# Low parts of weight panels five to nine: from VectorE to GpSimd, and two panels split one attention unit sooner

## The chip, the cores and the metric

One Trainium2 chip, all 8 of its cores, each with four of the 32 batch images and no exchange between cores. The metric is device microseconds of the slowest core, the median of the runs shown. Engine names are the profile's: PE is TensorE (matmul), DVE VectorE, ACT ScalarE, POOL GpSimd, SP SyncE, which here issues most of the DMAs.

## The reference, cut to what matters

A state-space token layer makes 128 tokens of 1024 values for each image (prelude, not touched here). Then one transformer block follows, in fp32 accuracy:

```
h = concat(cls_tok, tokens)                       # 129 rows per image, 1024 wide
q, k, v = layernorm(h) @ wq.T, @ wk.T, @ wv.T     # 32 heads of 32, 8 key/value heads
q, k = rope(q), rope(k)
attn = softmax(mask(q k^T / sqrt(32)))            # the first 128 keys are always allowed, causal
h = h + (attn @ v) @ wo.T
h = h + layernorm(h) @ W_q.T                      # W_q = sum_k alphas[k] * bases[k]
```

## The kernel before

**Weights.** The weights are cut into fourteen panels of 256 output columns (1 MB each): 0 values, 1 keys, 2 to 5 queries, 6 to 9 output projection, 10 to 13 the feed-forward weights that the prelude makes. A matmul needs fp32 accuracy from a reduced format, so each panel is split: ACT copies it rounded (the high part, step `("split", n)`, line 1111, one 128x2048 instruction), and another engine subtracts that from the panel (the low part, step `("low", n)`). Each product is then three matmuls per block of 128 rows (`three`, line 1307): high by high, high by low, low by high. For n in `VECTOR_SPLITS` (line 753) the low part is one DVE instruction of 128x2048 (line 1230); for the others it is four POOL instructions of 128x512 (line 1053). Before, panels 2 to 8 were DVE's and 9 to 13 POOL's.

**Buffers.** A panel lands in one of two stage buffers (`stage[n % 2]`). SP (line 1004) issues the load of panel n when the low part of panel n-2 is done (`split_low`) and, for n from 8, when POOL's `sums` of panel n-2 is done. The split parts lie in a ring of places (`place_of`): panel 8 takes the place of panel 4, panel 9 that of panel 5, and ACT waits until the last product with the old panel is done. The semaphores `split_high` and `split_low` count in panel order.

**Order.** `schedule()` writes one list of steps, and every engine goes through that list in order and does its own part of each step. So a step's place in the list sets what is queued behind it on each engine. Attention runs in eight units (an image and half of the heads), three stages deep. For unit u the steps are, with what each engine does:

- `sc`: PE scores into four banks (line 1405, waits for the rotated queries `roped`), DVE adds the mask (line 1253) and takes the row extremes (line 1257)
- `ex`: ACT exponentials of a quarter (line 1139)
- `on`: DVE sum and reciprocal (lines 1263, 1265); `rb`: POOL spreads the reciprocal over 512 columns (line 1080); `a`: PE transposes that (line 1424, waits for `spread`); `ac`: ACT copies it out (line 1121)
- `t`: PE transposes a quarter of the probabilities into the single bank pT (line 1416), ACT copies it out (line 1151), and the next transpose waits for that copy
- `pv`: PE product with the values (line 1433, waits for `ac` and the four copies); `am`: DVE divides (line 1269); `al`: ACT high part (line 1128); `tl`: DVE low part (line 1241)

`fill` puts other work in the slot `(u, j)`, j being the quarter of the previous unit that is turned there: the query products `("q", n)` (PE, then DVE lines 1204 and 1205, then two POOL instructions, lines 1091 and 1094), the output products `("o", panel, image, half)` (PE, then DVE line 1296), `("oc", n)` and `("sums", n)` for the class token (PE line 1379; POOL, three instructions, line 1069), the splits and low parts, and the second layer norm (`ms`, `m`, `y`; POOL's power is line 1043).

Of the kernel before, what the change touches and what calls it, by code (L numbers as in the profile page):

```python
# [44 lines left out]
V_PANEL, K_PANEL, Q_PANEL, O_PANEL, F_PANEL = 0, 1, 2, 6, 10  # L45
# [704 lines left out]

KEY_PARTS = (slice(0, 2), slice(2, 4))
CLS = NB
VECTOR_SPLITS = range(F_PANEL - 1)

STATS = {"ns": "n", "ms": "m"}
ITEMS = ("x", "cv", "cvt", "ck", "ckt", "v", "k", "q", "o", "oc", "y", "f", "fc")
# [2 lines left out]
def schedule():  # L759

    x = lambda tile: [("x", tile, 0), ("x", tile, 1)]  # L770
    y = lambda tile: [("y", tile, 0), ("y", tile, 1)]
    o = lambda b, half, *panels: [("o", p, b, half) for p in panels]
    s = [("ns", 2), ("n", 2), ("ns", 3), ("ck",), ("kp", 0), ("n", 3)] + x(2) + [("kp", 1)] + x(3) + [("split", 2)]
    s += [("cv",), ("ckt",), ("cvt",), ("low", 2), ("k", 0), ("split", 3), ("k", 1), ("q", 0), ("low", 3), ("q", 1)]
    s += [("split", 4), ("q", 2), ("low", 4), ("q", 3), ("v", 0), ("v", 1)]

    fill = {
        (0, 0): [("v", 2), ("sums", 6)], (0, 1): [("v", 3), ("split", 5)], (0, 2): [("low", 5), ("q", 4)],
        (1, 0): [("split", 6)], (1, 1): [("low", 6), ("q", 5)], (1, 2): [("split", 7), ("sums", 7), ("q", 6)], (1, 3): [("low", 7)],
        (2, 1): [("q", 7)], (2, 2): [("split", 8), ("oc", 0), ("sums", 8)], (2, 3): [("oc", 1)],  # L780
        (3, 0): o(0, 0, 0) + [("low", 8)], (3, 1): o(0, 0, 1), (3, 2): [("split", 9), ("oc", 2)],
        (3, 3): o(0, 0, 2) + [("low", 9), ("sums", 9)],
        (4, 0): o(0, 0, 3), (4, 1): o(1, 0, 0, 1), (4, 2): [("oc", 3)] + o(1, 0, 2) + [("ms", CLS)], (4, 3): o(1, 0, 3) + [("m", CLS)],
        (5, 0): y(CLS)[:1] + o(2, 0, 0), (5, 1): o(2, 0, 1), (5, 2): y(CLS)[1:] + o(2, 0, 2), (5, 3): o(2, 0, 3),
        (6, 0): o(0, 1, 0), (6, 1): o(0, 1, 1), (6, 2): o(0, 1, 2), (6, 3): o(0, 1, 3) + [("ms", 0)],
        (7, 0): o(1, 1, 0) + [("m", 0)], (7, 1): o(1, 1, 1), (7, 2): o(1, 1, 2) + y(0)[:1], (7, 3): o(1, 1, 3) + [("ms", 1)],
        (8, 0): y(0)[1:] + o(2, 1, 0) + [("m", 1)], (8, 1): o(2, 1, 1) + [("split", 10), ("low", 10)] + y(1)[:1],
        (8, 2): o(2, 1, 2) + y(1)[1:], (8, 3): o(2, 1, 3) + [("ms", 2)] + o(3, 0, 0),
    }
    first_exponentials = {  # L790
        (0, 0): (0,), (0, 1): (1,), (0, 2): (2,), (0, 3): (3,), (1, 0): (), (1, 1): (0, 1), (1, 2): (2, 3), (1, 3): (),
        (2, 0): (), (2, 1): (0, 1), (2, 2): (2,), (2, 3): (3,), (3, 0): (),
    }
    for u in range(UNITS + 1):
        for j in range(4):
            quarter = 4 * u + j - 1
            exponentials = [("ex", quarter // 4, quarter % 4)] if 0 <= quarter < 4 * UNITS else []
            if u < FIRST_UNITS or (u == FIRST_UNITS and j == 0):
                exponentials = [("ex", u, k) for k in first_exponentials[u, j]]
            turns = [("t", u - 1, j)] if u >= 1 else []  # L800
            late = 1 if u == 2 else 0
            if u < FIRST_UNITS:
                s += [("sc", u, k) for k in range(4)] if j == 0 else []
                s += turns + (exponentials if j < 3 else [])
            else:
                if u < UNITS:
                    s += {0: [("sc", u, 0), ("sc", u, 1)], 1: [], 2: [("sc", u, 3)], 3: []}[j]
                s += exponentials + turns if j == 0 else turns + (exponentials if j < 3 else [])
            if u >= 2 and j == 0:
                s += [("pv", u - 2)]  # L810
            if u >= 2 and j == 1:
                s += [("am", u - 2)]
            if u >= 1 and j == 1:
                s += [("on", u - 1), ("rb", u - 1)]
            if FIRST_UNITS <= u < UNITS and j == 1:
                s += [("sc", u, 2)]
            if u >= 2 and j == 1 + late:
                s += [("al", u - 2)]
            if u >= 2 and j == 2 + late:
                s += [("tl", u - 2)]  # L820
            if u >= 1 and j == 3:
                s += [("a", u - 1), ("ac", u - 1)]
            if j == 3:
                s += exponentials
            s += fill.get((u, j), [])
    last = UNITS - 1
    s += [("pv", last), ("m", 2)] + o(3, 0, 1) + [("am", last), ("al", last)] + o(3, 0, 2) + [("tl", last)]
    s += y(2)[:1] + o(3, 0, 3) + y(2)[1:]
    s += o(3, 1, 0) + [("split", 11), ("low", 11)] + o(3, 1, 1) + o(3, 1, 2) + o(3, 1, 3) + [("ms", 3)]
    s += [("f", 0, 0), ("m", 3), ("split", 12), ("f", 0, 1), ("low", 12), ("f", 0, 2), ("y", 3, 0), ("split", 13), ("f", 1, 0), ("y", 3, 1)]  # L830
    s += [("f", 1, 1), ("low", 13), ("fc",), ("f", 0, 3), ("f", 1, 2), ("f", 1, 3)]
    s += [("f", p, b) for p in range(2, 4) for b in range(NB)]
    return s
# [35 lines left out]
def transformer(nc, mem, io, block):  # L869

    SEQ = schedule()
    ITEM = {}
    for step in SEQ:
# [11 lines left out]
    with ExitStack() as ctx:  # L885
# [144 lines left out]
        def _(pool):  # L1030
# [6 lines left out]
            for step in SEQ:  # L1037
                kind = step[0]
                if kind in STATS:
# [4 lines left out]
                                            ALU.pow).then_inc(rstd_ready, 1)  # L1044
                if kind == "low" and step[1] not in VECTOR_SPLITS:
                    n = step[1]
                    pool.wait_ge(split_high, n + 1)

                    if n - 1 in VECTOR_SPLITS:
                        pool.wait_ge(split_low, n)  # L1050
# [103 lines left out]
        def _(dve):  # L1154
# [29 lines left out]
            def norm(step):  # L1184
                kind, tile = step
                i = NORMS[step]
                src = xn[tile - 2] if kind == "n" else xc if tile == CLS else x[:, tile]
                rows = norm_rows(kind, tile)

                earlier = [s for s, k in NORMS.items() if k == i - 2]  # L1190
                if earlier:
                    dve.wait_ge(item_ready, ITEM[("x" if earlier[0][0] == "n" else "y", earlier[0][1], 1)] + 1)
                dve.wait_ge(rstd_ready, i + 1)
                V_.tensor_scalar(xn[i % 2][rows, :], src[rows], mv[i % 2][rows, 0:1], rstd[i % 2][rows, :], ALU.subtract,
                                 ALU.mult).then_inc(xn_ready, 1)
# [16 lines left out]
            for step in SEQ:  # L1212
# [7 lines left out]
                elif kind in ("n", "m"):  # L1220
                    norm(step)
                elif kind == "low" and step[1] in VECTOR_SPLITS:
                    panel = step[1]
# [3 lines left out]

                    if panel - 1 not in VECTOR_SPLITS:
                        dve.wait_ge(split_low, panel)
# [280 lines left out]
```

## Time and profile before

| | us |
|---|---|
| median of 3 runs (lowest, highest) | 323.22 (322.58, 323.30) |
| the profiled execution, its own time | 322.1 |
| its span on the slowest core (core 6) | 320.3 |
| spans of the 8 cores | 316.9 to 320.3 |
| PE busy on core 6 | 267.4 (83%) |
| DVE, ACT, POOL busy on core 6 | 204.5, 163.9, 157.1 |

The span runs from the first to the last instruction; 1.8 us of the profiled execution lie around it. Times below are us from the start of core 6's span. Attention begins at about 137 and ends at about 258; the feed-forward layer follows.

### The profile page before, as it was taken

The numbers are of one execution on the slowest core, as the hardware profiler recorded it, in microseconds if no ns is written. First come the engines' busy times: TensorE is split into PE (matmuls) and PEld (weight loads), VectorE is DVE, ScalarE is ACT, GpSimd is POOL, SyncE is SP. The second block draws the span as 40 slices with busy tenths as digits, with TensorE's granted clock in tenths as the row PEclk, the third lists the DMA queues.
The fourth block names the chain that finished last, engine by engine and source line by source line (L and its number), as shares of the span: only waits on it lengthen the run. The fifth ranks groups of instructions, "written<-read, shape, count | busy, mean of one in ns | idle before, by whom it ended". The sixth has DMA issues, their size and how long they took to land.

```text
span 320.3 us, 7667 instructions; the slowest of 8 cores (316.9 to 320.3 us)
## 1 busy us (share of the span) xinstructions
PE 267.4 (83%) x3084; PEld 241.5 (75%) x3084; DVE 204.5 (64%) x371; ACT 163.9 (51%) x446; POOL 157.1 (49%) x129
## 2 busy tenths in 40 slices
PE   0447347759699999999999886999999899999996
PEld 0446347658699988997867665877977789999996
DVE  3899978789655744376958693896897575421111
ACT  3989724375816040047866894878888624210000
POOL 3659999999720475831594819110010616760000
PEclk9967757987789999999999997999999999999999
DMA  6965999664583582303023030300000030511111
GB/s 178 344 233 199 309 299 308 183 198 115 121 220 124 137 274 117 133 0 128 18 121 131 0 134 1 133 2 0 3 1 2 0 133 2 180 38 49 35 49 51
DMA packets 17203, 37.66 MB, mean 118 GB/s; under 512 B 9840, under 2 KB 12432, under 8 KB 13840
## 3 DMA queue, kind: packets, MB, share of 16 engines
q1 hardware_dynamic: 15872, 28.76, 29.3%
q0 software_dynamic: 1152, 8.39, 7.9%
q8 instruction: 25, 0.41, 0.6%
q14 instruction: 10, 0.08, 0.1%
q10 hardware_dynamic: 144, 0.02, 0.0%
HBM read 24.57 MB, written 8.40 MB: 103 GB/s over the span
## 4 chain that ended last, share of the span: by engine, by line
PE 67%; DVE 7%; POOL 7%; issue 7%; ACT 6%; DMA 4%; SPq 0%; DVEq 0%; ACTq 0%; POOLq 0%
PE pI L1311 34%; PE pS L1311 16%; PE pT L1416 4%; PE pW L719 4%; PE pO L1433 2%; DMA p_delta<-in_delta 2%; PE pS L1405 2%; ACT pr L1139 2%; POOL work L416 2%; DMA wfs<-x_tok 2%; PE pW L699 2%; POOL C L387 1%; ACT pt L1151 1%; PE pI L1345 1%; POOL work L417 1%
## 5 line engine op out<-in xcount | busy, mean ns | idle before, releaser
L1139 ACT ACTIVATE pr<-pr,top 128x128 f32<-128x128 f32 x128 | 49.5, 393 | 22.9 <-DVE top L1257 22.9
L1311 PE MATMUL pI<-w,th 128*128 128x256 f32 x208 | 40.4, 294 | 4.2 <-issue 2.9
L699 PE MATMUL pW<-pick,base 128*128 128x32 bf16 x768 | 21.2, 183 | 22.8 <-POOL pick L368 16.8
L719 PE MATMUL pW<-work 128*64 128x64 f32 x512 | 24.8, 269 | 16.3 <-DVE work L685 10.0
L699 PEld LDWEIGHTS pW<-pick,base 128*128 128x128 bf16 x768 | 20.5, 100 | 23.3 <-POOL pick L368 16.9
L1311 PEld LDWEIGHTS pI<-w,th 128*128 128x128 f32 x208 | 33.1, 196 | 6.3 <-issue 4.2
L1296 DVE TENSOR_TENSOR x<-pI,x 128x256 f32<-128x256 f32 x37 | 15.5, 420 | 34.3 <-PE pI L1311 34.1
L719 PEld LDWEIGHTS pW<-work 128*64 128x64 f32 x512 | 22.7, 181 | 18.1 <-issue 15.1
L1091 POOL TENSOR_TENSOR rs<-rs,rope 128x512 f32<-128x512 f32 x10 | 16.8, 1676 | 33.3 <-DVE rs L1205 20.8
L1151 ACT ACTIVATE pt<-pT 128x512 f32<-128x512 f32 x32 | 18.9, 591 | 22.5 <-PE pT L1416 19.2
L1311 PE MATMUL pI<-w,tl 128*128 128x256 f32 x104 | 29.9, 287 | 0.0
L1311 PE MATMUL pI<-wh,th 128*128 128x256 f32 x96 | 28.2, 294 | 0.0
L1311 PE MATMUL pI<-wh,tl 128*128 128x256 f32 x96 | 27.2, 283 | 0.0
L1311 PE MATMUL pI<-wl,th 128*128 128x256 f32 x96 | 27.1, 283 | 0.0
L1139 ACT ACTIVATION_READ_ACCUMULATOR pr<-pr,top 128x1 f32 x128 | 24.6, 192 | 0.0
L1080 POOL COPY last_tokens<-rec 128x512 f32<-128x512 f32 x8 | 6.8, 853 | 34.1 <-DVE rec L1265 34.1
L1416 PE MATMUL pT<-ident,pr 128*128 128x128 f32 x128 | 20.0, 280 | 3.7 <-ACT pt L1151 3.6
L1253 DVE TENSOR_TENSOR pr<-pS,mask 128x512 f32<-128x512 f32 x32 | 21.6, 674 | 2.1 <-PE pS L1405 2.1
L1257 DVE TENSOR_REDUCE top<-pr 128x4 f32<-128x516 f32 x32 | 22.1, 691 | 1.1
L416 POOL TENSOR_TENSOR work<-C,phase 128x512 f32<-128x512 f32 x16 | 20.7, 1296 | 1.7 <-PE pW L719 1.5
L1311 PE MATMUL pI<-th,w 128*128 128x512 f32 x64 | 20.8, 397 | 0.0
L1311 PEld LDWEIGHTS pI<-w,tl 128*128 128x128 f32 x104 | 20.4, 196 | 0.0
(243 smaller groups left out, 770.9 us busy)
## 6 DMA issues: line engine op xcount, KB each, us to landing
stage<-in_panels SPq DMA_DIRECT2D x10, 1024.0 KB, 6.0
base<-in_bases POOLq DMA_DIRECT2D x8, 1024.0 KB, 9.0
wf<-wfs SPq DMA_DIRECT2D x4, 1024.0 KB, 6.5
stage<-wf SPq DMA_DIRECT2D x4, 1024.0 KB, 5.2
x<-x_tok SPq DMA_DIRECT2D x4, 512.0 KB, 10.8
out_tokens<-x SPq DMA_DIRECT2D x16, 128.0 KB, 1.9
x_tok<-xk SPq DMA_DIRECT2D x10, 128.0 KB, 3.8
wfs<-x_tok SPq DMA_DIRECT2D x2, 512.0 KB, 4.8
```

The source lines that it names most:

```text
L416: G_.tensor_tensor(b_view(B2[i % DEEP]), *b_product(C2, D2, i), ALU.mult).then_inc(b2_ready, 1)
L699: last = nc.tensor.matmul(pW[n % 2 if n < LATE else 1][:, i, OB * b:OB * (b + 1)], base[n % NBASE][:, b, P * i:P * (i + 1)], pick[:, NPART ...
L719: last = nc.tensor.matmul(pK[i % 2][64 * r:64 * r + NB * NA, q * NBT:(q + 1) * NBT], G[u][:, h * NB * NA:(h + 1) * NB * NA], b[u][:, h * N ...
L1080: nc.gpsimd.tensor_copy(recb.rearrange("p (m j d) -> p m j d", m=4, j=4), rec[u % 2][:].rearrange("p (j m) -> p m j", m=4).unsqueeze(3) .b ...
L1091: nc.gpsimd.tensor_tensor(both(rs[r % 2][:]), both(rs[r % 2][:]), sin, ALU.mult).then_inc(sin_done, 1)
L1139: last = nc.scalar.activation(v, v, ACT.Exp, scale=-1.0, bias=top[par][:, 4 * j + m:4 * j + m + 1], accum_out=sums[par][:, 4 * j + m:4 * j ...
L1151: nc.scalar.activation(pt[j][:], pT[:], ACT.Copy).then_inc(pt_copied, 1)
L1253: V_.tensor_tensor(v, four(pS[j]), mask[:].unsqueeze(1).broadcast_to([P, 4, T]), ALU.add).then_inc(masked, 1)
L1257: V_.tensor_reduce(tops(top[par], j), with_zero(pr[par], j), AX.X, ALU.min).then_inc(top_ready, 1)
L1296: V_.tensor_tensor(res, bank[:, 0:PW], res, ALU.add).then_inc(item_taken, 1)
L1311: last = nc.tensor.matmul(out, lhs(a, i), rhs(b, i), start=(i == blocks.start and k == 0), stop=(i == blocks.stop - 1 and k == 2))
L1416: last = nc.tensor.transpose(pT[:, m * T:(m + 1) * T], pr[u % 2][:, c:c + T], ident[:])
```

## The change

The low parts of panels 5, 6, 7 and 8 become four POOL instructions each (panel 9's already were). The splits of panels 8 and 9 move forward in the list by half a unit and by a unit; `sums` 8 and 9, `low` 8 and 9, `oc` 0 move with them. The product of panel 9 with image 0 comes after those of panels 6 and 7 with image 1. Split and low part of panel 10 move from slot (8, 1) to the end of slot (8, 2), behind the second half of image 1's layer norm `y`.

```diff
-VECTOR_SPLITS = range(F_PANEL - 1)
+VECTOR_SPLITS = range(Q_PANEL + 3)
...
-        (2, 1): [("q", 7)], (2, 2): [("split", 8), ("oc", 0), ("sums", 8)], (2, 3): [("oc", 1)],
-        (3, 0): o(0, 0, 0) + [("low", 8)], (3, 1): o(0, 0, 1), (3, 2): [("split", 9), ("oc", 2)],
-        (3, 3): o(0, 0, 2) + [("low", 9), ("sums", 9)],
-        (4, 0): o(0, 0, 3), (4, 1): o(1, 0, 0, 1), (4, 2): [("oc", 3)] + o(1, 0, 2) + [("ms", CLS)], (4, 3): o(1, 0, 3) + [("m", CLS)],
+        (2, 0): [("oc", 0), ("split", 8)], (2, 1): [("q", 7), ("sums", 8)], (2, 2): [("low", 8), ("split", 9)], (2, 3): [("oc", 1)],
+        (3, 0): o(0, 0, 0) + [("low", 9)], (3, 1): o(0, 0, 1) + [("sums", 9)], (3, 2): [("oc", 2)],
+        (3, 3): o(0, 0, 2),
+        (4, 0): o(1, 0, 0), (4, 1): o(1, 0, 1) + o(0, 0, 3), (4, 2): [("oc", 3)] + o(1, 0, 2) + [("ms", CLS)], (4, 3): o(1, 0, 3) + [("m", CLS)],
...
-        (8, 0): y(0)[1:] + o(2, 1, 0) + [("m", 1)], (8, 1): o(2, 1, 1) + [("split", 10), ("low", 10)] + y(1)[:1],
-        (8, 2): o(2, 1, 2) + y(1)[1:], (8, 3): o(2, 1, 3) + [("ms", 2)] + o(3, 0, 0),
+        (8, 0): y(0)[1:] + o(2, 1, 0) + [("m", 1)], (8, 1): o(2, 1, 1) + y(1)[:1],
+        (8, 2): o(2, 1, 2) + y(1)[1:] + [("split", 10), ("low", 10)], (8, 3): o(2, 1, 3) + [("ms", 2)] + o(3, 0, 0),
```

In the diff `o(b, half, panels)` gives image, half, then panel (0 to 3 for panels 6 to 9).

## Rows read from the trace of the kernel before

**Rows 1.** The page, part 1: busy time and share of the span of each engine.

```profile
PE 267.4 (83%) x3084; PEld 241.5 (75%) x3084; DVE 204.5 (64%) x371; ACT 163.9 (51%) x446; POOL 157.1 (49%) x129
```

**Rows 2.** Waits of PE between 136 and 262: total, times, longest (core 6).

```profile
PE pI L1311 <- issue: 2.9, 1, 2.9
PE pI L1345 <- DVE tl L1244: 1.4, 1, 1.4
```

**Rows 3.** The chain that ended last, from 193 to 261: start, duration, what.

```profile
193.38 2.90 issue
196.28 2.90 PE pI L1311 x12
...
261.04 0.44 PE pI L1345 x4
```

**Rows 4.** Busy times by stretch, core 6; the number before the DMA share is the granted clock.

```profile
181.00:193.40 12.40, 10.80 (x108) 8.00 (x100) 10.98 (x19) 10.46 (x37) 4.61 (x5) 1.00 0.23 87
...
196.30:199.20 2.90, 2.90 (x14) 2.90 (x15) 0.00 (x0) 0.00 (x0) 2.74 (x3) 0.50 0.00 0
```

**Rows 5.** The same view for all cores; core 2, the three us after its stall.

```profile
197.00:200.00 3.00, 3.00 (x27) 3.00 (x26) 2.93 (x6) 2.75 (x10) 2.51 (x3) 1.00 0.00 0
```

**Rows 6.** Timeline of POOL: start, duration, line, instruction, count, idle before it.

```profile
135.03 1.29 POOL L1069 TENSOR_TENSOR wsum<-stage 128x512 f32<-128x512 f32 x1
136.40 2.66 POOL L1069 TENSOR_TENSOR wsum<-wsum,stage 128x512 f32<-128x512 f32 x2
150.83 1.27 POOL L1091 TENSOR_TENSOR rs<-rs,rope 128x512 f32<-128x512 f32 x1 [11.77 <-DVE rs L1205]
152.18 1.30 POOL L1094 TENSOR_TENSOR QT<-QT,rs 128x512 f32<-128x512 f32 x1
156.44 2.54 POOL L1080 COPY last_tokens<-rec 128x512 f32<-128x512 f32 x1 [2.96 <-DVE rec L1265]
...
178.44 1.72 POOL L1069 TENSOR_TENSOR wsum<-stage 128x512 f32<-128x512 f32 x1
...
186.99 0.61 POOL L1080 COPY last_tokens<-rec 128x512 f32<-128x512 f32 x1 [4.09 <-DVE rec L1265]
191.22 4.96 POOL L1053 TENSOR_TENSOR w<-stage,w 128x512 fp32r<-128x512 f32 x4 [3.62 <-ACT w L1111]
```

**Rows 7.** Timeline of DVE: the low parts of panels 5 and 7, and a `tl`.

```profile
145.78 2.29 DVE L1230 TENSOR_TENSOR w<-stage,w 128x2048 fp32r<-128x2048 f32 x1 [1.59 <-ACT w L1111]
...
165.13 2.27 DVE L1230 TENSOR_TENSOR wl<-stage,wh 128x2048 fp32r<-128x2048 f32 x1
...
177.65 1.38 DVE L1241 SCALAR_TENSOR_TENSOR tl<-ob,vcol,th 128x512 fp32r<-128x512 f32 x1 [1.38 <-ACT th L1128]
```

**Rows 8.** Timeline of ACT: copies from pT, and the split of panel 8.

```profile
167.53 0.60 ACT L1151 ACTIVATE pt<-pT 128x512 f32<-128x512 f32 x1 [2.13 <-PE pO L1433]
...
177.52 1.90 ACT L1111 ACTIVATE w<-stage 128x2048 fp32r<-128x2048 f32 x1
179.33 0.58 ACT L1151 ACTIVATE pt<-pT 128x512 f32<-128x512 f32 x1
```

**Rows 9.** Timeline of PE: scores of unit 3, turn 2 of unit 2, transpose of its reciprocals.

```profile
178.54 1.17 PE L1405 MATMUL pS<-KT,QT 32*128 32x128 f32 x32 [0.71 <-POOL QT L1094]
...
187.94 0.63 PE L1416 MATMUL pT<-ident,pr 128*128 128x128 f32 x4 [1.36 <-ACT pt L1151]
188.40 0.60 PE L1424 MATMUL pO<-ident,last_tokens 128*128 128x128 f32 x4
```

**Rows 10.** DMAs into the stage buffers between 140 and 275, issue to landing.

```profile
DMA to landing us min/median/max: 4.7/4.8/6.1
```

**Rows 11.** Timelines of ACT, then of POOL, around panel 10's split.

```profile
249.42 1.90 ACT L1111 ACTIVATE after_queries<-stage 128x2048 fp32r<-128x2048 f32 x1
```

```profile
251.40 5.46 POOL L1053 TENSOR_TENSOR after_queries<-stage,after_queries 128x512 fp32r<-128x512 f32 x4 [1.60 <-ACT after_queries L1111]
257.84 0.55 POOL L1043 TENSOR_TENSOR rstd<-mv,minus_half 128x1 f32<-128x1 f32 x1 [0.98 <-DVE mv L1182]
```

## The prediction

> **What bounds the kernel now.** I read the busy shares first: PE is busy for 83% of the span, every other engine for under two thirds [rows 1]. Work taken off DVE is therefore worth only the PE idle time that it ends. The waits of PE say where that is: one wait of 2.9 us without a named releaser, and one of 1.4 us for a `tl` write [rows 2]. The chain puts the first at 193.38 [rows 3]. In the list, PE stands there before the product of panel 9 with image 0, which needs the low part of panel 9, and POOL's four pieces of it run from 191.22 to 196.18 [rows 6]. The product that follows then takes 2.90 us for 12 matmuls [rows 3], at a granted clock of 0.50, which is 1.2 of 2.4 GHz, after the 2.9 us without matmuls [rows 4]; at the full clock it is half of that, so the fall cost 1.45 us. Core 2 kept its full clock at the same place [rows 5], so this part varies between cores. A third loss is 1.36 us at 187.94, where the copy out of pT was late [rows 9]: DVE had been in the low part of panel 8, so `am` and with it ACT's `al` came late. What can be won is thus 2.9 + 1.45 + 1.36 us here and 1.4 us at panel 10.
>
> **Durations for what moves.** A low part is 2.27 us on DVE (panel 7's) [rows 7] and 4.96 us in four pieces on POOL [rows 6]. Four panels move: DVE loses 9.1 us, POOL gains 19.8 us. The other POOL steps here: a rotation 2.65 us (150.83 to 153.48), a `sums` 4.0 us (135.03 to 139.06), an `rb` copy 0.6 us when nothing is in its way [rows 6].
>
> **Panel 5.** DVE's old low part began at 145.78, behind ACT's split [rows 7], so POOL now works from there to 150.8, just when the rotation of query product 4 began at 150.83 [rows 6]. POOL was idle in between for 11.77 us. Cost nothing; that idle time was the cover.
>
> **Panels 6 and 7.** From `rb` of unit 0 at 156.44 on, POOL has no idle time any more. Its program is then: `rb` 0.6, low 6 5.0, rotation 2.6, `sums` 7 4.0, rotation 2.6, low 7 5.0. I take 4.9 for a low part inside a queue, since the next instruction starts before the last piece ends. Low 6 ends at 162.0, low 7 at 176.1. PE's products with these panels come after 181, so they aren't late. Two things are. `rb` of unit 1 comes behind low 7 and ends at 176.7, some tenths after PE, which has nothing else to do there, could use it. The rotation of query product 7 follows and ends at 179.3 to 180.0, where before the scores of unit 3 could start at 178.54 [rows 9]: 0.8 to 1.5 us. On DVE two low parts are gone, so the masks of unit 2 start 1.5 us sooner, but PE was not waiting for them.
>
> **Split 8 and `oc` 0.** Panel 8 is loaded when low 6 is done, 162.0, plus about 4.8 us [rows 10]: 166.8. ACT gets to the split after the copy at 167.53 [rows 8], so it does not wait. It delays the copy of the next turn by 1 us, behind which PE has a 5.5 us query product: nothing. `oc` 0 (1.0 us of PE) goes into a PE gap of 0.87 us at 167.4: a gain of under 1 us, which is spent in the next waits.
>
> **Split 9.** This is a new wait. The load of panel 9 needs low 7, now at 176.1, and lands at 180.9 [rows 10]. ACT reaches the split at about 177.8, so it stands for 3 us, and then splits to 182.8. Behind it on ACT is the copy of turn 3 of unit 1, at 179.33 before [rows 8], now at 182.8: 3.5 us late. PE's next turn waits for that copy, then `pv`, the products and all the exponentials. From that copy to PE's transpose of the reciprocals (`a` of unit 2, 188.40 [rows 9]) was 9.07 us with 1.36 of waiting, which the empty DVE saves: 7.7 us. So PE would get to that transpose at 190.5, or 192.0 if the gap before (about 2.5 us behind another of 1.9 us) lowers the clock.
>
> **Low 8, low 9 and `rb` of unit 2.** This decides. In the new list `low` 8 and `low` 9 both stand ahead of `rb` of unit 2 on POOL. From 176.1: `rb` 0.6, rotation 2.6, `sums` 8 4.0, low 8 4.9, low 9 4.9, `rb` 0.6, which ends at 193.7. DVE's `tl` has two SBUF inputs, and beside it a POOL instruction grew from 1.29 to 1.72 us [rows 6, 7]; two of these fall on the POOL queue, 0.43 each: 194.6. Bounds: 193.7 with none, and 195.7 if every such DVE instruction, the small ones of `on` too, costs its whole length. I take 194.6, since the measured 0.43 is the nearest row. The old copy began at 186.99, set free by DVE's `on` [rows 6]; `on` is some 1 us later now, at about 188, so POOL's queue alone sets it. PE waits there, in `a` of unit 2, 6.3 us later than at 188.40. From that transpose to the end of `pv` was 4.98 us (188.40 to 193.38 [rows 3, 9]), 4.75 without its short wait for a copy, which ACT will have made early. Then comes the product with panel 6 in place of that with panel 9, 1.63 us with its start: 194.7 + 4.75 + 1.63 = 201.1. Before, this point was 196.28 + 2.90 = 199.18 [rows 3]. **+1.9 us.** The wait for low 9 is gone, since it is done at about 194 and its product is asked for at about 204 because of the swap; a wait for `rb` stands in its place, a few steps earlier in the list. From there on PE's work and order are the same, `sums` 9 ends at 199 ahead of `oc` 3, and the banks still alternate.
>
> On one thing the Trainium skill would shift this sum: "SBUF — State Buffer", section "SBUF: two separate sides", says that VectorE with two SBUF inputs and GpSimd hold their shared port pair for a whole instruction, and that whichever begins first blocks the other. The 2.54 us copy beside the old DVE low part (0.61 us alone) agrees [rows 6]. By that rule each `tl` would cost POOL its full 0.74 us, and the step would be +2.5 instead of +1.9 us.
>
> **Panel 10.** ACT's split leaves its place ahead of the high part of `y`, and PE's 1.4 us wait [rows 2] goes. But the split now starts at about 252.4, so POOL's pieces run from 254.3 to 259.3, and the power of the next norm, in POOL's list behind them, comes at 259.3 to 259.8, in place of 257.84 [rows 11]. DVE's norm takes it to 260.7. PE wants it for `y` of image 2, at 261.04 before [rows 3], at 259.6 without the wait. So the gap moves from 251 to 259, and what stays is **-0.1 us** (between -1.4, if POOL were faster, and +0.3).
>
> **Sum.** +1.9 - 0.1 = +1.8 us. The profiled execution took 322.1 us, 1.1 below the median of the runs, so it would take 323.9, and the median goes from 323.22 to 325.0.
>
> **The rivals.**
> - *The clock falls again.* The new stall before `a` of unit 2 is 2 to 4 us long. If the slowest core's clock falls behind it, as at 196.3 [rows 4] and unlike core 2 [rows 5], another 1.45 us comes on top: +3.2, 326.5. For it: a stall of 2.9 us did this. Against: the one of 1.36 us did not (1.00 over 181.0 to 193.4) [rows 4], and the first new stall may shorten the second. Chance 0.25.
> - *Faster: ACT's wait for panel 9 decides, not POOL.* If POOL's queue reaches `rb` of unit 2 before PE does, PE comes to `a` at 190.5 to 192.0 in place of 192.8, the point from which the time is as before (199.18 - 4.75 - 1.63). That is -2.3 to -0.8, with ACT's delayed exponentials about -1.3: 321.9. It needs POOL 1 to 2 us shorter over a queue of 38 us. Chance 0.17.
> - *Faster: nothing takes the wait's place.* POOL's and ACT's queues both hold, and 2.9 + 1.45 us come back: -4.4, 318.9. Against it are the ends of low 7 and low 9 worked out above. Chance 0.08.
> - *Slower still.* The load of panel 9 takes the 6.1 us of the longest one [rows 10] and both clock falls count, some +5: 328. Chance 0.05.
>
> **How the numbers follow.** My forecast, +1.8, has 0.45; its own spread of the unknowns is +0.3 to +2.8. About 0.2% (0.65 us) is what a measurement of this kernel can tell from none. Slower by more: 0.25 + 0.05 + 0.36 of the 0.45, about 0.65. Faster: 0.08 + 0.14 = 0.22. Within: 0.13. The range holds forecast, first rival and most of the second: 321.4 to 327.0, with 0.08 below it, 0.05 above it and some of the edges outside.
>
> **What would show it.** In the profile after: POOL without idle time from 156 to 194; low 9 ending at 193 to 195 and the third `rb` copy right behind it; ACT idle for 3 us for a DMA before the split at 181; PE idle before L1405 and L1416 between 178 and 184, and idle again before the L1424 transpose at 194 to 195, with no 2.9 us wait behind `pv` of unit 2; DVE's L1230 down from seven to three; a wait of about 1.2 us before the transposes of `y` of image 2. I am wrong if `rb` of unit 2 is over by 192, or if POOL's pieces take clearly less than 1.24 us each, or if PE does not wait for it.

## The result, and the profile after

The changed kernel takes 325.25 us, the median of 20 runs, against 323.20 us for the kernel before in the same runs: a ratio of 1.0066, with a 95% interval from 1.0048 to 1.0084. It is slower by some 2 us. All ratios leave out the executions in which one half of the chip ran at a lower clock and took some per cent longer (here one of the 20, at 348.88 us). The profiled execution took 326.16 us; its slowest core is now core 2, with a span of 324.4 us.

The waits of PE between 136 and 266, on that core (total, times, longest):

```profile
PE pT L1416 <- ACT pt L1151: 4.7, 4, 2.6
PE pO L1424 <- POOL last_tokens L1080: 2.4, 2, 1.8
PE pI L1345 <- DVE xn L1194: 1.3, 1, 1.3
PE pS L1405 <- POOL QT L1094: 1.3, 1, 1.3
```

The wait of 2.9 us of [rows 2] is gone and so is the one for a `tl`. In their place stand four: for ACT's copy of turn 3 of unit 1 (2.6), for the spread of unit 2 (1.8), for the rotation of query product 7 (1.3), and for the norm of image 2 (1.3).

POOL's timeline shows the queue that the forecast added up:

```profile
157.40 0.61 POOL L1080 COPY last_tokens<-rec 128x512 f32<-128x512 f32 x1 [2.96 <-DVE rec L1265]
157.97 5.04 POOL L1053 TENSOR_TENSOR wl<-stage,wh 128x512 fp32r<-128x512 f32 x4
...
172.17 5.03 POOL L1053 TENSOR_TENSOR wl<-stage,wh 128x512 fp32r<-128x512 f32 x4
177.12 0.63 POOL L1080 COPY last_tokens<-rec 128x512 f32<-128x512 f32 x1
177.69 1.29 POOL L1091 TENSOR_TENSOR rs<-rs,rope 128x512 f32<-128x512 f32 x1
179.06 1.59 POOL L1094 TENSOR_TENSOR QT<-QT,rs 128x512 f32<-128x512 f32 x1
...
184.53 9.95 POOL L1053 TENSOR_TENSOR w<-stage,w 128x512 fp32r<-128x512 f32 x8
194.43 1.07 POOL L1080 COPY last_tokens<-rec 128x512 f32<-128x512 f32 x1
195.47 1.27 POOL L1069 TENSOR_TENSOR wsum<-stage 128x512 f32<-128x512 f32 x1
```

No row from the copy at 157.40 to `sums` 9 at 195.47 carries idle time. The eight pieces at 184.53 are panels 8 and 9, and unit 2's spread comes behind them; in [rows 6] the same copy began at 186.99. The copy at 157.40 is 0.61 us long, where the DVE low part beside it had made it 2.54 us [rows 6].

ACT in the same stretch, its exponentials left out:

```profile
168.98 1.91 ACT L1111 ACTIVATE w<-stage 128x2048 fp32r<-128x2048 f32 x1
...
181.91 1.91 ACT L1111 ACTIVATE w<-stage 128x2048 fp32r<-128x2048 f32 x1 [3.34 <-DMA stage<-in_panels]
183.73 0.58 ACT L1151 ACTIVATE pt<-pT 128x512 f32<-128x512 f32 x1
```

The split of panel 8 does not wait; that of panel 9 stands 3.34 us for the load (3.3 to 4.5 over the eight cores), and the copy behind it is the one at 179.33 in [rows 8]. PE's timeline:

```profile
180.70 1.17 PE L1405 MATMUL pS<-KT,QT 32*128 32x128 f32 x32 [1.26 <-POOL QT L1094]
184.45 0.63 PE L1416 MATMUL pT<-ident,pr 128*128 128x128 f32 x4 [2.58 <-ACT pt L1151]
185.01 1.76 PE L1433 MATMUL pO<-pt,V 128*32 128x512 f32 x8
...
193.10 0.63 PE L1416 MATMUL pT<-ident,pr 128*128 128x128 f32 x4 [0.56 <-ACT pt L1151]
195.56 1.11 PE L1424 MATMUL pO<-ident,last_tokens 128*128 128x128 f32 x4 [1.82 <-POOL last_tokens L1080]
```

`pv` takes 1.76 us behind the first stall (1.07 where it stands at 167.29 in the same timeline), and the four transposes 1.11 us (0.60 in [rows 9]) behind the second. Busy times by stretch give the clock in the column before the DMA share:

```profile
184.40:188.00 3.60, 3.55 (x18) 1.87 (x19) 0.23 (x1) 2.63 (x11) 3.60 (x4) 0.62 0.00 0
188.00:193.70 5.70, 5.14 (x36) 4.10 (x35) 4.30 (x9) 3.97 (x16) 5.70 (x6) 0.94 0.55 181
193.70:195.60 1.90, 0.07 (x2) 0.05 (x1) 1.66 (x3) 1.28 (x6) 1.90 (x3) 0.97 0.06 22
195.60:199.10 3.50, 3.50 (x20) 3.37 (x20) 0.00 (x0) 2.39 (x11) 3.34 (x3) 0.53 0.00 0
```

**A ruler.** The prelude ends at another time on every core and in every execution (the first spread, at 156.44 in [rows 6], lies between 152.6 and 157.4 over the cores of this profile). So kernels are compared below from that spread on, on all eight cores of their profiled executions. Three distances are read from the timelines of POOL and PE: from the start of unit 0's spread to PE's transpose of unit 2's reciprocals (A; before, 188.40 - 156.44 = 31.96), from that spread to the first turn behind the product of [rows 3], at 199 there (B), and from there to the start of the last matmul (C).

```
kernel                      A               B               C                 ratio to before (95%)
before                      31.93 to 31.97  41.32 to 42.55  118.28 to 119.47
changed                     37.61 to 38.16  43.86 to 45.89  117.98 to 118.07  1.0066 (1.0048, 1.0084)
low 9 behind the spread     36.26 to 38.63  42.44 to 44.82  118.00 to 118.03  1.0046 (1.0020, 1.0071)
split 9 later               38.07 to 38.11  45.68 to 47.02  117.99 to 118.02  1.0113 (1.0091, 1.0135)
both later                  32.73 to 32.81  38.97 to 39.04  118.01 to 118.06  0.9874 (0.9849, 0.9899)
order alone                 34.42 to 35.95  41.41 to 42.14  118.00 to 118.07  0.9956 (0.9940, 0.9973)
engine alone                32.74 to 32.80  41.33 to 42.50  118.32 to 119.44  0.9993 (0.9971, 1.0015)
panel 10 alone              31.95 to 31.97  41.34 to 42.54  118.27 to 119.43  1.0001 (0.9978, 1.0025)
both later, norm first      32.73 to 32.77  38.97 to 39.00  116.49 to 116.53  0.9825 (0.9791, 0.9859)
swap alone                  31.93 to 31.98  39.45 to 39.49  118.49 to 118.53  0.9935 (0.9901, 0.9969)
panel 7 on VectorE          32.05 to 32.10  38.29 to 38.34  116.48 to 116.52  0.9819 (0.9792, 0.9845)
swap and norm first         31.95 to 31.97  39.45 to 39.48  117.03 to 117.08  0.9858 (0.9813, 0.9902)
```

Each row is one execution, eight cores. Where the cores of a kernel differ by a microsecond or more in B or C, it is mostly the clock: at 41.3 the cores of the kernel before still had it, at 42.5 they had lost it by then. In the two versions where ACT stands for the load of panel 9 ("changed" and "low 9 behind the spread"), that wait also differs between cores, from 3.3 to 4.7 us.

### The profile page after: what moved, and what is told of

It is laid out like the page before. It is cut to its first block, busy times and chain, and to the rows that moved or that the text cites. A ratio compares the mean times of both kernels' runs of the same rounds, so it can differ in the third digit from the quotient of the medians.

```text
span 324.4 us, 7679 instructions; the slowest of 8 cores (319.5 to 324.4 us)
## 1 busy us (share of the span) xinstructions
PE 269.2 (83%) x3084; PEld 241.6 (74%) x3084; DVE 199.4 (61%) x367; ACT 164.1 (51%) x446; POOL 172.2 (53%) x145
## 4 chain that ended last, share of the span: by engine, by line
PE 50%; POOL 18%; issue 4%; DVE 3%; DMA 2%; ACT 2%; POOLq 0%; SPq 0%; ACTq 0%; DVEq 0%
PE pI L1311 27%; PE pS L1311 14%; POOL wl L1053 3%; POOL w L1053 3%; POOL work L416 2%; PE pT L1416 2%; POOL wsum L1069 2%; POOL work L417 2%; PE pS L1405 2%; DMA xn<-x_tok 2%; POOL after_queries L1053 2%; PE pO L1433 2%; POOL QT L1094 1%; PE pI L1345 1%; POOL rs L1091 1%
## 5 line engine op out<-in xcount | busy, mean ns | idle before, releaser
L1053 POOL TENSOR_TENSOR w<-stage,w 128x512 fp32r<-128x512 f32 x16 | 20.0, 1281 | 10.7 <-ACT w L1111 10.7
L1053 POOL TENSOR_TENSOR wl<-stage,wh 128x512 fp32r<-128x512 f32 x16 | 20.7, 1328 | 7.3 <-ACT wh L1111 7.3
L1257 DVE TENSOR_REDUCE top<-pr 128x4 f32<-128x516 f32 x32 | 22.1, 691 | 1.1
L1080 POOL COPY last_tokens<-rec 128x512 f32<-128x512 f32 x8 | 5.4, 673 | 32.4 <-DVE rec L1265 32.4
L1311 PEld LDWEIGHTS pI<-wh,th 128*128 128x128 f32 x96 | 18.7, 195 | 4.1 <-issue 4.1
```

The source lines that it names most:

```text
L1053: last = nc.gpsimd.tensor_tensor(wl[place_of(n)].rearrange("p i n -> p (i n)")[:, c], stage[n % 2][:, c], wh[place_of(n)].rearrange("p i n ...
L1257: V_.tensor_reduce(tops(top[par], j), with_zero(pr[par], j), AX.X, ALU.min).then_inc(top_ready, 1)
L1311: last = nc.tensor.matmul(out, lhs(a, i), rhs(b, i), start=(i == blocks.start and k == 0), stop=(i == blocks.stop - 1 and k == 2))
```

## The experiments

**Low 9 behind the spread, ScalarE's wait left alone.**

```diff
-        (3, 0): o(0, 0, 0) + [("low", 9)], (3, 1): o(0, 0, 1) + [("sums", 9)], (3, 2): [("oc", 2)],
+        (3, 0): o(0, 0, 0), (3, 1): o(0, 0, 1) + [("low", 9), ("sums", 9)], (3, 2): [("oc", 2)],
```

> The changed kernel with one step moved: the low part of panel 9 stands behind the spread of unit 2's reciprocals on GpSimd (with sums 9) instead of ahead of it. Theory 1 (the cost is GpSimd's queue in front of that spread): the copy is done at about 191 to 192, PE no longer waits before the transpose of the reciprocals, 1.8 us and on some cores a fall of the clock go, so 2 to 3.5 us faster than the changed kernel, from level to 1.5 us faster than the kernel before. Theory 2 (the cost is ScalarE standing for panel 9's load): that wait is untouched, so the time stays as in the changed kernel, about 2 us slower than before.

Measured: 1.0046 (1.0020 to 1.0071), still slower than before, and not clearly different from the changed kernel, since the intervals overlap. On its slowest core, core 5, the timelines of POOL and ACT read:

```profile
196.20 0.61 POOL L1080 COPY last_tokens<-rec 128x512 f32<-128x512 f32 x1 [2.57 <-DVE rec L1265]
```

```profile
186.37 1.91 ACT L1111 ACTIVATE w<-stage 128x2048 fp32r<-128x2048 f32 x1 [3.71 <-DMA stage<-in_panels]
```

POOL is now idle for 2.57 us ahead of the spread, so its queue does not hold PE at this point any more. Yet A was 37.6 to 38.2 and is 36.3 to 38.6, because ACT's wait, with the clock that it costs, brings PE there hardly sooner: no core waits for the spread any more. B and C together are 160.4 to 162.8 in place of 161.9 to 163.9. Theory 1 as I stated it falls: its gain of 2 to 3.5 us did not come.

**Split 9 later, the queue left alone.**

```diff
-        (2, 0): [("oc", 0), ("split", 8)], (2, 1): [("q", 7), ("sums", 8)], (2, 2): [("low", 8), ("split", 9)], (2, 3): [("oc", 1)],
-        (3, 0): o(0, 0, 0) + [("low", 9)],
+        (2, 0): [("oc", 0), ("split", 8)], (2, 1): [("q", 7), ("sums", 8)], (2, 2): [("low", 8)], (2, 3): [("oc", 1)],
+        (3, 0): o(0, 0, 0) + [("split", 9), ("low", 9)],
```

> The changed kernel with only the split of panel 9 moved, behind the first turn of unit 2; low 8 and low 9 stay ahead of unit 2's spread on GpSimd. It is the fourth corner of a square with the changed kernel, the one with low 9 moved, and the one with both moved. Theory 1 (GpSimd's queue alone holds PE at the transpose of unit 2's reciprocals): PE does not wait for ScalarE at 182 to 184, comes to the transpose 5 us early and waits there until about 38 us after the start of unit 0's spread, as in the changed kernel; the first product behind it runs at the lower clock; 1.5 to 3 us slower than before. Theory 2 (ScalarE's wait alone): the transpose comes at about 33 us and the kernel is 4 us faster than before. The two together, each of which alone is enough, is what the runs so far suggest: then this one is slow too.

Measured: 1.0113 (1.0091 to 1.0135), the slowest of all, 3.7 us over before where 1.5 to 3 was expected. The waits of PE on its slowest core:

```profile
PE pO L1424 <- POOL last_tokens L1080: 6.2, 2, 5.6
PE pT L1416 <- ACT pt L1151: 2.4, 3, 0.9
```

PE gets to the transpose early and stands 5.6 us for the spread; A is 38.1 on every core, which is POOL's queue and nothing else. All eight cores lose their clock at this stall, and keep the lower one longer: B less A is 7.6 to 8.9, where it is 6.2 to 7.7 in the changed kernel, and B grows to 45.7 to 47.0.

**Both later.**

```diff
-        (2, 0): [("oc", 0), ("split", 8)], (2, 1): [("q", 7), ("sums", 8)], (2, 2): [("low", 8), ("split", 9)], (2, 3): [("oc", 1)],
-        (3, 0): o(0, 0, 0) + [("low", 9)], (3, 1): o(0, 0, 1) + [("sums", 9)], (3, 2): [("oc", 2)],
+        (2, 0): [("oc", 0), ("split", 8)], (2, 1): [("q", 7), ("sums", 8)], (2, 2): [("low", 8)], (2, 3): [("oc", 1)],
+        (3, 0): o(0, 0, 0) + [("split", 9)], (3, 1): o(0, 0, 1) + [("low", 9), ("sums", 9)], (3, 2): [("oc", 2)],
```

> The changed kernel with the low part of panel 9 behind unit 2's spread and the split of panel 9 one slot group later, behind the first turn of unit 2, when its load has landed. Both theories: neither wait is left; the transpose of the reciprocals comes at about 189 on core 6's scale, the wait of 2.9 us of the kernel before does not come back, so 2.4 to 3.8 us faster than the kernel before. Theory 1 expects more than half of the step from the changed kernel to come already in the run that moves the low part alone, theory 2 nearly all of it here. A third theory, that the slower engine itself costs the time: no faster than before.

Measured: 0.9874 (0.9849 to 0.9899), 4.1 us faster than before. A is 32.8 and B 39.0 on all cores: neither stall is left and no core loses its clock. Against the changed kernel, one edit alone gave 0.6 us back (within the noise), the other made it worse by 1.5, both together gave 6 us. Either of the two waits was enough to spoil the stretch. This answers both theories: each named one of two causes and took it for the only one.

**Order alone, panels 5 to 8 on VectorE.**

```diff
-VECTOR_SPLITS = range(Q_PANEL + 3)
+VECTOR_SPLITS = range(F_PANEL - 1)
```

> The change without its first line: the new order, with panels 5 to 8 on VectorE as before. Theory 1: low 8 and the load of panel 9 are early, GpSimd has only low 9 in front of unit 2's spread and ends it at about 188, the 2.9 us wait goes and nothing replaces it: 3 to 5 us faster than before. Theory 2: the same, since panel 9 has landed by 174 and ScalarE does not stand. Rival: the new order itself is at fault (split 9 and low 9 too early for what is behind them): no faster than before.

Measured: 0.9956 (0.9940 to 0.9973), faster, but by 1.4 us in place of 3 to 5. Three timelines of its slowest core, of DVE, POOL and PE, show the new wait:

```profile
177.56 2.27 DVE L1230 TENSOR_TENSOR w<-stage,w 128x2048 fp32r<-128x2048 f32 x1
```

```profile
177.75 3.21 POOL L1091 TENSOR_TENSOR rs<-rs,rope 128x512 f32<-128x512 f32 x1 [1.21 <-DVE rs L1205]
```

```profile
182.69 2.09 PE L1405 MATMUL pS<-KT,QT 32*128 32x128 f32 x32 [3.15 <-POOL QT L1094]
```

The early low part of panel 8 starts on DVE 0.2 us ahead of POOL's rotation of query product 7 and holds it until it is done: 3.21 us in place of 1.27. The scores of unit 3 wait 3.15 us for it and run at half speed. In the changed kernel, with that low part on POOL, the same scores wait 1.26 us. No run moved panel 8's low part by itself, so what its engine is worth in the new order is not shown.

**Engine alone, in the old order.**

```diff
-VECTOR_SPLITS = range(F_PANEL - 1)
+VECTOR_SPLITS = range(Q_PANEL + 3)
```

> Only the first line of the change: panels 5 to 8 on GpSimd in four pieces, in the old order. Theory 1: low 8 ends at about 188 and the spread right behind it, just in time, low 9 starts at 191 as before, so the 2.9 us wait stays and the times differ by -0.5 to +0.7 us from before. Third theory (GpSimd's slower pieces cost by themselves): about 2 us slower.

Measured: 0.9993 (0.9971 to 1.0015), no difference. In the old order the slower pieces cost nothing that this can tell (0.7 us either way); the third theory falls. The scores of unit 3 wait 0.6 us longer and the spread of unit 2 is now waited for, 0.6 us; the wait for the copy shrinks from 1.36 to 0.56, and that for low 9 from 2.9 to 2.4 us.

**Panel 10 alone.**

```diff
-        (8, 0): y(0)[1:] + o(2, 1, 0) + [("m", 1)], (8, 1): o(2, 1, 1) + [("split", 10), ("low", 10)] + y(1)[:1],
-        (8, 2): o(2, 1, 2) + y(1)[1:],
+        (8, 0): y(0)[1:] + o(2, 1, 0) + [("m", 1)], (8, 1): o(2, 1, 1) + y(1)[:1],
+        (8, 2): o(2, 1, 2) + y(1)[1:] + [("split", 10), ("low", 10)],
```

> The kernel before with only the move of panel 10's split and low part behind image 1's second half of y. The forecast's step: the 1.4 us wait at 251 goes, a wait of 1.3 us comes at 260 because the norm's power stands behind GpSimd's four pieces, net -0.1 us (-0.5 to +0.3). Rival: the whole 1.4 us is won.

Measured: 1.0001 (0.9978 to 1.0025), and C is 118.5 where the cores of the kernel before that kept their clock have 118.45. The wait of 1.4 us at `y` of image 1 became one of 1.3 us at `y` of image 2:

```profile
PE pI L1345 <- DVE xn L1194: 1.3, 1, 1.3
```

**Both later, and panel 10's low part behind the norm.** On top of "both later":

```diff
-        (8, 2): o(2, 1, 2) + y(1)[1:] + [("split", 10), ("low", 10)], (8, 3): o(2, 1, 3) + [("ms", 2)] + o(3, 0, 0),
+        (8, 2): o(2, 1, 2) + y(1)[1:] + [("split", 10)], (8, 3): o(2, 1, 3) + [("ms", 2), ("low", 10)] + o(3, 0, 0),
```

> The version with both steps of panel 9 later, and panel 10's low part behind the power of image 2's norm on GpSimd. If the 1.3 us wait of PE before y of image 2 is due to the four pieces ahead of the power, it goes, and the time from the first turn of unit 4 to the last matmul falls from 118.0 to 116.7 us: 5.4 us faster than the kernel before (ratio 0.983). Rival: panel 10's low part, now later, makes the next loads or panel 11's low part late, and the gain is under 0.5 us.

Measured: 0.9825 (0.9791 to 0.9859), 5.7 us faster than before. C falls from 118.0 to 116.5. POOL's timeline has the power (line 1043) ahead of the four pieces:

```profile
252.50 0.55 POOL L1043 TENSOR_TENSOR rstd<-mv,minus_half 128x1 f32<-128x1 f32 x1 [6.40 <-DVE mv L1182]
253.01 5.95 POOL L1053 TENSOR_TENSOR after_queries<-stage,after_queries 128x512 fp32r<-128x512 f32 x4
```

**Swap alone.** The kernel before with the product of panel 9 two products later.

```diff
-        (4, 0): o(0, 0, 3), (4, 1): o(1, 0, 0, 1),
+        (4, 0): o(1, 0, 0), (4, 1): o(1, 0, 1) + o(0, 0, 3),
```

> The kernel before with one thing changed: the product of panel 9 with image 0 comes two products later. GpSimd's low part of panel 9 ends as before, 39.7 us after the start of unit 0's spread, and the product now comes at about 40.4, so PE's 2.9 us wait and the fall of the clock behind it go, and no other wait is new: the first turn of unit 4 at 38.4 us in place of 41.3 to 42.5, 3.4 to 4.5 us faster than before (ratio about 0.988). If this holds, the rest of the change was not needed for its gain. Rival: low 9 is still late by 1 to 2 us, and half of the gain is left. The time from there to the end should fall from 118.45 to 118.0 if the swap is also what took PE's 0.5 us wait before oc 3 away.

Measured: 0.9935 (0.9901 to 0.9969), 2.1 us faster, short of the 3.4 to 4.5 expected. The 2.9 us wait is gone and every core keeps its clock, but B is 39.5, not 38.4: the next turn now comes before ACT, with its backlog of exponentials and split 9, has made its copy.

```profile
197.66 0.63 PE L1416 MATMUL pT<-ident,pr 128*128 128x128 f32 x4 [0.93 <-ACT pt L1151]
```

C did not fall to 118.0: 0.5 us of PE's wait before `oc` 3 is still there, now for `sums` 9. So the swap does not take it away. In "order alone" C is 118.0, so the order does: the new places of the splits and low parts of panels 8 and 9, of `oc` 0 and of `sums` 8 and 9 are what is left of it, and no run took these by themselves.

**Swap and norm first.** That, with the panel 10 order of the version above.

> The swap alone, with panel 10's split behind y of image 1 and its low part behind the power of image 2's norm. The two gains lie in different stretches and should add up: 38.4 and 116.5 us, 1.5 us faster than the swap alone, 5 to 6 us faster than the kernel before (ratio 0.983 to 0.985), level with the version that keeps panel 7 on VectorE.

Measured: 0.9858 (0.9813 to 0.9902), 4.6 us faster than before, a little short of the 5 to 6 expected (the interval reaches them). C falls by 1.45 us as it did on top of "both later", so the two gains add up.

**Panel 7 back on VectorE.**

```diff
-VECTOR_SPLITS = range(Q_PANEL + 3)
+VECTOR_SPLITS = (0, 1, 2, 3, 4, 7)
...
-        (3, 0): o(0, 0, 0) + [("low", 9)], (3, 1): o(0, 0, 1) + [("sums", 9)], (3, 2): [("oc", 2)],
+        (3, 0): o(0, 0, 0), (3, 1): o(0, 0, 1) + [("low", 9), ("sums", 9)], (3, 2): [("oc", 2)],
...
-        (8, 2): o(2, 1, 2) + y(1)[1:] + [("split", 10), ("low", 10)], (8, 3): o(2, 1, 3) + [("ms", 2)] + o(3, 0, 0),
+        (8, 2): o(2, 1, 2) + y(1)[1:] + [("split", 10)], (8, 3): o(2, 1, 3) + [("ms", 2), ("low", 10)] + o(3, 0, 0),
```

> The changed kernel with panel 7's low part back on VectorE (panels 5, 6 and 8 stay on GpSimd), low 9 behind unit 2's spread, and panel 10's low part behind the norm. GpSimd's queue is 5 us shorter, panel 9 loads about 8 us sooner, so ScalarE's split of panel 9 does not stand although it is at the place of the change; scores of unit 3 at 22.1 us instead of 23.3 after unit 0's spread, the transpose of unit 2's reciprocals at 31.6 to 32.2, the first turn of unit 4 at about 38: 1 us faster than the version with both later and norm first, 6.4 us faster than the kernel before (0.980). Against: VectorE's long instruction holds sums 7 back by 2 us.

Measured: 0.9819 (0.9792 to 0.9845), for 0.980 expected. B is 38.3 on every core, 0.7 us under the two versions with 39.0. The medians, 318.09 and 317.78 us, don't tell it from "both later, norm first". Split 9 stands at the place of the change and does not wait:

```profile
178.75 1.90 ACT L1111 ACTIVATE w<-stage 128x2048 fp32r<-128x2048 f32 x1
180.55 0.58 ACT L1151 ACTIVATE pt<-pT 128x512 f32<-128x512 f32 x1
```

Up to the end of this stretch the version differs from "low 9 behind the spread" only in the engine of panel 7's low part, and B went from 42.4 to 44.8 there to 38.3: the low part that the next load waits for is done at once on DVE, and ACT's wait is gone.

## Why the prediction was right or wrong

The direction and the size held: 325.0 us was forecast and 325.25 measured. That it is as near as this is in part luck. The forecast went from a core that had lost its clock (core 6 before) to one that keeps it. On the four cores of the changed kernel that kept it at the second stall, B + C went from 160.8, the value of core 6, to 161.9 to 162.3: +1.1 to +1.5 for +1.8. On the four that lost it again it went to 163.8: +3.0, which is the first rival (+3.2). The measured 2 us lie between the two. Its steps fared as follows.

- **Where the gain was looked for**: right. Swap alone takes the 2.9 us wait and the clock loss away and gains 2.1 us, and "both later" gains 4.1. The third rival ("nothing takes the wait's place") had put that case at -4.4.
- **Panel 5, and panels 6 and 7**: right. The idle time covered panel 5, and the scores of unit 3 begin 23.3 us after the first spread in place of 22.1: 1.2 us late, where 0.8 to 1.5 was forecast. PE stands 0.6 us for the spread of unit 1, "some tenths" in the forecast. The DVE relief bought nothing there.
- **Split 8 and `oc` 0**: right, as no wait of ACT stands before the split.
- **Split 9**: the wait was right, 3.34 us on core 2 for 3 forecast. The step after it failed. I let PE come from the late copy to the transpose in 7.7 us, 1.45 more if the clock fell, at A = 34.1 to 35.6. In the changed kernel PE took 9.9 to 10.9 us for this way and was there at 36.3 to 37.5. The run with low 9 moved shows the way by itself: 9.8 to 10.9 us, A = 36.3 to 38.6. Two terms were too small. The empty DVE does not save the whole 1.36 us: 0.56 us of waiting for a copy stay, and with panel 7 on VectorE, where no clock fell, the way takes 8.4 us. And the clock fell at the stall on every core (0.62 in the changed kernel's rows) and cost 1.4 to 2.5 us over those 8.4.
- **Low 8, low 9 and the spread, "this decides"**: the sum was right to 0.1 us on core 2, the word was wrong. The transpose was forecast at 194.7 on the old core 6, A = 38.3, and came at 37.6 to 38.2. But ACT's wait alone would have brought it to nearly the same time: on three cores PE stood only 0.2 to 0.7 us for the spread, on five 1.6 to 1.8. So the queue was one of two sufficient causes. The rival built on ACT's wait deciding, forecast faster by 1.3 us, is refuted: with POOL out of the way the kernel is 1.5 us slower than before.
- **The end of the stage**: forecast +1.9 us at the first turn of unit 4. Three cores that hardly stood at the second stall are at B = 43.9, the one that stood there and kept its clock at 44.3, the others at 45.7 to 45.9, against 41.3 to 42.5. In the comparison of the whole (B + C, core by core), 159.8 to 162.0 before became 161.9 to 163.9, about +2. My B was 201.1 - 156.44 = 44.7, made of a transpose 0.1 to 0.7 us too late and a way behind it 0.1 us too long. The rival with a second clock fall is thus not one case against the other: it happened on four of the eight cores in one execution, and the slowest core of the profile, core 2, was one of them.
- **Panel 10**: right, 0.0 measured for -0.1 (its own terms, 1.4 us won and about 1.2 lost, give -0.2), by the mechanism given, since with the power first 1.5 us appear. But C of the changed kernel is 0.45 us shorter than on the cores that kept their clock before, which I had not forecast: it comes with the new order, not with the swap (118.5), the engine (118.45) or panel 10 (118.5).
- **The port**: I counted 0.43 us for each `tl` on POOL's queue; the changed kernel shows 0.29 (1.59 for 1.30, line 1094) and 0.46 (1.07 for 0.61, line 1080), 0.75 for 0.86 together. Both times `tl` began while POOL was still in the instruction before (178.60 against an end at 178.98, 193.94 against 194.48) and took 0.93 and 1.08 us itself, for 0.74 alone. That POOL's next instruction had only the rest of `tl` to wait for is my reading of these two places. Where a long DVE instruction begins just ahead, as in "order alone", a 1.27 us rotation took 3.21 us. By the Trainium skill, "SBUF — State Buffer", section "SBUF: two separate sides", the first to begin holds the pair for its whole instruction. With that the 3.21 us agree; the 0.74 us for each `tl` that I had worked out from it are not seen here.

What stays open: why some cores keep their clock behind a stall of the same length and others don't; and what the new places of the splits, `oc` and `sums` are worth without the rest.

## What to carry to other kernels

When work moves to a slower engine, add up that engine's queue up to each thing that others wait for, and do the same for the loads that the moved work sets free; here both ended within 2 us of each other, so mending one showed almost nothing and mending the other made it slower. A step that others wait for within a microsecond (a spread, a norm's power, a copy out of the only bank) goes ahead of bulk work on its engine. And try the smallest part of a change by itself: the swap of one product removed the known wait, and putting one 0.55 us power ahead of four pieces gave another 1.5 us.

## What the runs showed of the hardware that I had not expected

- **Small DVE instructions stand behind POOL's pieces.** The sum of `on` has two SBUF inputs of 16 columns and takes 0.17 us alone. On DVE's timeline of the version with panel 7 on VectorE, with POOL in the pieces of panel 8 (184.16 to 189.16), it takes 1.24:

```profile
184.89 0.68 DVE L1269 TENSOR_TENSOR ob<-pO,ob 128x512 f32<-128x512 f32 x1
185.49 1.24 DVE L1263 TENSOR_TENSOR ecls<-sums,ecls 128x16 f32<-128x16 f32 x1
186.76 0.25 DVE L1265 RECIPROCAL rec<-ecls 128x16 f32<-128x16 f32 x1
```

  The instruction beside it that reads PSUM keeps its 0.68 us. In none of the twelve profiles does this sum take more than 1.28 us, about the length of one piece. A low part as one POOL instruction (4.57 us in the prelude) was not tried here.
- **The clock can fall at a stall of 1.6 to 1.8 us.** In the changed kernel five cores stood 1.58 to 1.82 us for unit 2's spread. On four of them (2, 3, 4 and 6) the four transposes behind it took 0.97 to 1.12 us, on core 1, behind 1.58 us, 0.66. This stall did not come by itself: ahead of it lie one turn of 0.63 us and a wait of 0.56, so PE had little work for some 3 us. In the kernel before, behind 2.9 us, six of eight cores fell and two did not.
